# One copy for a slot of k and q, rows six partitions apart, and a reordered start, in a cross-attention kernel

**Profiler page.** The page is one execution under the profiler, slowest core; times in us unless marked ns, Lnnn a source line. Parts: engine busy times, 40 slices in busy tenths (PEclk is TensorE's granted clock), DMA queues, the critical chain, the costliest instruction groups (busy, mean ns, idle before and its releaser), DMA issues.

```text
span 258.7 us, 7970 instructions
## 1 busy us (share of the span) xinstructions
PE 216.3 (84%) x3324; PEld 200.9 (78%) x3324; DVE 173.4 (67%) x377; ACT 123.8 (48%) x269; POOL 86.9 (34%) x100
## 2 busy tenths in 40 slices
PE   0974089759979999999699995999999988699795
PEld 0974069649968988989599895989998987599695
DVE  2683046495799768977687593767896669349661
ACT  3568203128922785378305960278338813541050
POOL 5345121113842085128410751128414511212300
PEclk9998559776999999999979996799999999779999
DMA  6999992006900395049801892059406930100011
GB/s 204 292 208 225 186 160 90 4 8 114 125 7 4 109 179 86 5 136 141 98 3 50 172 127 27 5 159 151 62 4 121 130 44 3 44 0 3 3 41 41
DMA packets 24255, 23.10 MB, mean 89 GB/s; under 512 B 2908, under 2 KB 23964, under 8 KB 24220
## 3 DMA queue, kind: packets, MB, share of 16 engines
q1 hardware_dynamic: 21616, 19.75, 43.7%
q10 hardware_dynamic: 2604, 2.85, 4.5%
HBM read 7.62 MB, written 2.10 MB: 38 GB/s over the span
## 4 chain that ended last, share of the span: by engine, by line
PE 41%; DVE 19%; DMA 15%; SPq 13%; issue 8%; ACT 3%; POOL 1%; ACTq 0%; POOLq 0%; DVEq 0%
PE bank L1049 11%; SPq L341 10%; PE bank L1051 8%; PE bank L1050 8%; DMA k_stack<-part_k 8%; DMA k_stack<-mask_rows 5%; PE bank L1123 4%; DVE mx L813 4%; DVE recip L859 3%; PE scores L1079 3%; DVE g_hi L876 2%; PE bank L1194 2%; DMA col<-in_cols 2%; DVE st L831 1%; PE bank L1066 1%
## 5 line engine op out<-in xcount | busy, mean ns | idle before, releaser
L859 DVE RECIPROCAL recip<-bank 128x256 f32<-128x256 f32 x16 | 28.1, 1754 | 21.3 <-PE bank L1123 21.3
L1049 PE MATMUL bank<-proj_hi,g_hi 128*128 128x256 f32 x128 | 39.0, 304 | 3.7 <-DVE g_lo L878 3.6
L1049 PE MATMUL bank<-z_hi,fc_hi 128*128 128x256 f32 x128 | 38.8, 303 | 2.2 <-DVE z_lo L924 2.2
L1051 PE MATMUL bank<-proj_lo,g_hi 128*128 128x256 f32 x128 | 36.8, 287 | 0.0
L1050 PE MATMUL bank<-proj_hi,g_lo 128*128 128x256 f32 x128 | 36.8, 287 | 0.0
L1051 PE MATMUL bank<-z_lo,fc_hi 128*128 128x256 f32 x128 | 36.4, 284 | 0.0
L1050 PE MATMUL bank<-z_hi,fc_lo 128*128 128x256 f32 x128 | 36.3, 284 | 0.0
L813 DVE TENSOR_REDUCE mx<-scores 128x16 f32<-128x1024 f32 x16 | 19.5, 1221 | 24.4 <-PE scores L1079 24.4
L563 POOL TENSOR_TENSOR o_lo<-o,o_hi 128x256 fp32r<-128x256 f32 x16 | 18.3, 1142 | 46.4 <-ACT o_hi L611 46.4
L549 POOL TENSOR_TENSOR rs<-ve,power 128x1 f32<-128x1 f32 x16 | 9.8, 614 | 62.3 <-DVE ve L839 62.3
L618 ACT ACTIVATE fc_raw<-bank,fc_bias 128x256 f32<-128x256 f32 x64 | 26.5, 468 | 6.4 <-PE bank L1051 6.2
(11 more groups left out here) (121 smaller groups left out, 586.0 us busy)
## 6 DMA issues: line engine op xcount, KB each, us to landing
k_stack<-part_k SPq DMA_DIRECT2D x48, 128.0 KB, 5.0
q_stack<-part_q SPq DMA_DIRECT2D x48, 128.0 KB, 5.8
x_in<-in_x SPq DMA_DIRECT2D x8, 256.0 KB, 3.4
ctx_in<-in_ctx_t SPq DMA_DIRECT2D x7, 256.0 KB, 4.3
out<-y SPq DMA_DIRECT2D x7, 256.0 KB, 2.2
fc_raw<-in_fc_w ACTq DMA_DIRECT2D x1, 1024.0 KB, 10.4
proj_raw<-in_proj_w ACTq DMA_DIRECT2D x1, 1024.0 KB, 15.8
ctx_in<-in_ctx_t ACTq DMA_DIRECT2D x1, 256.0 KB, 4.0
```

What stands on the lines that cost most here:

```text
L859: ve.reciprocal(recip[:], bank7[:, 1, :, :]).then_inc(recip_made, 1)
L1049: mm(out_ap, a_hi, b_hi, start=first, stop=False, skip_group_check=True)
L1051: return mm(out_ap, a_hi, b_lo, start=False, stop=last, skip_group_check=True)
```

**Starting point.**

| | us |
|---|---|
| median of 3 runs | 260.54 |
| lowest, highest | 257.79, 260.97 |
| the profiled execution's own time | 260.51 |
| its span, first to last instruction | 258.7 |
| outside the span | 1.8 |
| busy: TensorE, VectorE, ACT, POOL | 216.3, 173.4, 123.8, 86.9 |
| mean granted TensorE clock | 0.921 |

**Reference program.**

```python
h = layer_norm(x, ln1_w, ln1_b)
q = heads(h @ q_w + q_b); k = heads(ctx @ k_w + k_b); v = heads(ctx @ v_w + v_b)
p = softmax(where(mask, q @ k.T * 0.25, min))     # per sequence and head, 64 x 64
hidden = merge(p @ v) @ cproj_w + cproj_b + x
y = gelu(layer_norm(hidden, ln2_w, ln2_b) @ fc_w + fc_b) @ proj_w + proj_b   # 1024 inner
return hidden + y
```

**Patch.** A slot's rows now stand six partitions apart: row d of slot n is partition 6d + n. q and k stand in one tile (`stack_kq`), their parts in another (`parts`), and one DMA carries a slot of both (256 KB, pieces of 1 KB): 6 copies a group. The mask row goes first. SP loads fc_w before the first mask row, cproj_w and cproj_b behind group 0's copies, proj_w and proj_b behind group 1's. k and q of group 1 use other PSUM banks (bank4, bank5) than groups 0 and 2 (bank0, bank1). q's bias sum stands behind `make_k(0)`, fc's before `make_v(1)`. q and v of group 2 are made in the second step. proj's low part is made by POOL. The maxima are turned in two matmuls of 16 rows instead of one of 32.

```diff
-                sp.dma_start(stacks[g.slot][HD * n:HD * (n + 1), :, :]
-                             .rearrange("r (h m) t -> r h (m t)", m=KC),
-                             part[name, k][g.slot][:].rearrange("p m t -> p (m t)")) \
+            def stack_parts(g):
+                for k in range(PARTS):
+                    sp.wait_ge((k_lead, k_second, k_third)[k], g.count(1, 1))
+                    sp.wait_ge((q_lead, q_second, q_third)[k], g.count(1, 1))
+                    for n in range(SLOTS):
+                        if max(K_SLOTS[n], Q_SLOTS[n]) == k:
+                            k_at, q_at = K_SLOTS[n], PARTS + Q_SLOTS[n]
+                            sp.dma_start(stack_kq[g.slot][n:MASK_ROW:SLOTS]
+                                         .rearrange("r h s t m w -> r (h s) (t m w)"),
+                                         parts[g.slot][:, k_at:q_at + 1:q_at - k_at]
+                                         .rearrange("p s t m w -> p s (t m w)")) \
+                              .then_inc(stacked[g.slot], 16)
...
             # SP, first_step
                 load_ctx(Group(0, 2))
+                load_w("fc", fc_raw, fc_w)
+                sp.wait_ge(mask_ready, 1)
+                sp.wait_ge(stacks_set[0], 16)
+                stack_mask(a)
+                stack_parts(a)
+                load_w("c", w_raw["c"], cproj_w)
+                load_row(cb_rows, cproj_b, cb_loaded)
             # SP, second_step
+                stack_mask(a)
+                stack_parts(a)
+                load_w("proj", proj_raw, proj_w)
+                load_row(pb_rows, proj_b, pb_loaded)
...
             # POOL, second_step
+                pool.wait_ge(bias_ready, 3)
                 x_and_bias(b)
+                third_k(Group(0, 2))
+                third_q(Group(0, 2))
                 rest_of_o(b, 0); rest_of_o(b, 1); row_scale(b, 0); row_scale(b, 1)
+                x_and_bias(a)
+                pool.wait_ge(w_high["proj"], 1)
+                gp.tensor_tensor(proj_lo[:], proj_raw[:], proj_hi[:].bitcast(F32),
+                                 ALU.subtract).then_inc(w_split["proj"], 1)
...
             # ACT, second_step
                 second_k(a); second_q(a); high_of_ctx(Group(0, 2)); scaled_high("fc", ...)
                 keep_maxima(b, 0); stack_maxima(b, 0)
+                keep_v(a, zeroed=True)
+                high_of_z(Group(0, 2))
                 keep_maxima(b, 1); stack_maxima(b, 1)
+                high(w_hi["c"], w_raw["c"], w_high["c"])
+                lead_k(Group(0, 2))
                 exp(b, 0)
+                lead_q(Group(0, 2))
                 exp(b, 1)
+                second_k(Group(0, 2)); second_q(Group(0, 2))
                 o_lead(b, 0); keep_maxima(a, 0); stack_maxima(a, 0); o_lead(b, 1)
+                high(proj_hi, proj_raw, w_high["proj"])
...
             # VectorE, first_step: mask_rows (now 8x512) between variance1(1) and left_k(0)
+                ve.tensor_scalar(mask_rows[:], mask_u8[:].rearrange("g (t w) -> g t w", t=TT)
+                                 .unsqueeze(2).broadcast_to([G, TT, KC, P]), 1.0, -MASKED, ...)
...
             # TensorE, first_step
-                column_sums(bank7[:, 0, 0, 0:KC], w_raw["q"], "ln1_b", range(KC))
                 turn_z(a)
                 make_k(a)
+                column_sums(bank7[:, 0, 0, 0:KC], w_raw["q"], "ln1_b", range(KC))
                 make_q(a)
             # TensorE, second_step, the new order
                 turn_z(a); make_k(a); make_q(a)
+                column_sums(bank7[:, 1, 0, 0:MB], fc_raw, "ln2_b", range(MB))
                 make_v(a, 0); make_v(a, 1); first_score(b)
+                turn_z(Group(0, 2)); make_k(Group(0, 2)); turn_maxima(b, 0); score(b, 1)
+                # cproj's bias (2 matmuls); turn_maxima(b, 1); make_q(Group(0, 2))
                 shift(b, 0); shift(b, 1); weigh(b, 0); first_score(a); weigh(b, 1)
+                make_v(Group(0, 2), 0)
                 turn_maxima(a, 0); project(b, 0, a); score(a, 1)
+                make_v(Group(0, 2), 1)
                 project(b, 1, a)
...
             # full_step on every engine
-                lead_k(a), left_k(a), third_k(a), make_q(a), make_v(a, 0), ...
+                the same, if not first_full(c)
```

More of the change, by code:

```diff
@@ L67 @@
 N_COLS = 14 + MB
-def head_pos(h):
-    return (h % 8) * 2 + h // 8
 class Group:
@@ L346, in stack_mask @@
-            def stack_mask(g):
[L347 to L357, removed]
+            def stack_mask(g):
+                sp.dma_start(k_stack[g.slot][MASK_ROW:MASK_ROW + 1].rearrange("r h t m w -> r h (t m w)"),
+                             mask_rows[g.c:g.c + 1].rearrange("r t m w -> r (t m w)").unsqueeze(1)
+                             .broadcast_to([1, H // KC, KC * GT])) \
+                  .then_inc(stacked[g.slot], 16)
@@ L537, in last_mlp, with third @@
                 keep_hidden(c, 1)
-            def third(g, n, second, stacked, per_load, made):
+            def third(g, n, second, made):
                 pool.wait_ge(second, g.count(1, 1))
-                wait(pool, stacked[g.slot], g.loads(per_load, before=1))
+                wait(pool, stacked[g.slot], g.loads(16 * LOADS, before=1))
                 gp.tensor_tensor(part[n, 2][g.slot][:], rest[n][:], part[n, 1][g.slot][:],
@@ L573, in fetch_table, with lead @@
                 sc.activation(table_scratch[:], one_rows[0:1, 0:1], func)
-            def lead(g, n, made, bank, bias, stacked, per_load, first):
+            def lead(g, n, made, bank, bias, first):
                 act.wait_ge(made, g.count(1, 1))
-                wait(act, stacked[g.slot], g.loads(per_load, before=1))
+                wait(act, stacked[g.slot], g.loads(16 * LOADS, before=1))
                 for m in range(KC):
-                    last = sc.activation(part[n, 0][g.slot][:, m, :], bank[:, m, :], ACT.Identity, bias=bias[:, m:m + 1])
+                    last = sc.activation(part[n, 0][g.slot][:, :, m, :], in_tiles(bank[:, m, :]), ACT.Identity,
+                                         bias=bias[:, m:m + 1])
                 last.then_inc(first, 1)
@@ L816, in maxima @@
                 wait(dve, n_turned, g.count(2, p - 1))
-                lead, rest = [n_parts[p][:, k, :].rearrange("p (i w) -> p w i", w=2) for k in range(N_PARTS)]
+                lead, rest = [n_parts[p][:, :, k, :] for k in range(N_PARTS)]
                 m = mx[p][:].rearrange("p (w i) -> p w i", w=2)
@@ L851, in left @@
                 for m in range(KC):
-                    last = ve.scalar_tensor_tensor(rest[n][:, m, :], bank[:, m, :], bias[:, m:m + 1],
-                                                   part[n, 0][g.slot][:, m, :], ALU.add, ALU.subtract)
+                    last = ve.scalar_tensor_tensor(rest[n][:, :, m, :], in_tiles(bank[:, m, :]), bias[:, m:m + 1],
+                                                   part[n, 0][g.slot][:, :, m, :], ALU.add, ALU.subtract)
                 last.then_inc(rest_made, 1)
@@ L980, in full_step @@
                 normal2(c, 0)
-                left_k(a)
+                if not first_full(c):
+                    left_k(a)
                 normal2(c, 1)
-                left_q(a)
+                if not first_full(c):
+                    left_q(a)
                 rest_of_z2(c)
@@ L1088, in turn_maxima @@
                     pe.wait_ge(n_kept, g.count(2, 1))
-                mm(n_t_ps, n_parts[p][:].rearrange("p k h -> p (k h)"), ident_b[:], start=True, stop=True,
-                   skip_group_check=True).then_inc(n_turned, 1)
+                for m in range(KC):
+                    last = mm(n_t_ps[:, P * m:P * m + P], n_parts[p][:, m, :, :].rearrange("p k h -> p (k h)"), ident_b[:],
+                              start=(m == 0), stop=True, skip_group_check=True)
+                last.then_inc(n_turned, 1)
             def shift(g, p):
@@ L1173, in turn_z @@
                 pe.wait_ge(z_made, a.count(1, 1))
-                if a.c < 3:
-                    wait(pe, q_left, a.c)
-                else:
+                if a.c == 2:
+                    pe.wait_ge(q_left, 1)
+                elif a.c > 2:
                     pe.wait_ge(hid_made, a.count(2, -3))
-                turn(bank1, z).then_inc(z_turned, 1)
+                turn(q_bank(a), z).then_inc(z_turned, 1)
             def turn_z2(c):
```

259 lines of the change are left out of this document (122 added, 137 removed).

**Estimate beforehand.** TensorE was taken to bound the kernel wherever its operands are there in time. Start -5.6, first score to first store -2.3, steady steps -7.6: 258.7 - 15.5 = 243.2, plus 1.8 = 245.0 us; range 238.5 to 253.5.

**After the run.** New time over old: 0.935, so faster.

The changed kernel takes 243.47 us, the median of 4 runs (241.62 to 244.28), against 260.71 of the kernel before on the same chip (257.79 to 260.97): ratio 0.935, 95% interval 0.927 to 0.944. The profiled execution of it took 244.01, with a span of 242.2. The forecast was 245.0, in a range from 238.5 to 253.5.

A forecast was written before the change was run, and what follows sets the result against it.

The forecast's parts named there:

- The forecast A: Whole kernel: the predicted time of 245.0 us, own range 241 to 249, chance 0.60.
- The steady steps: Five full steps: faster copies end waits and clock falls, -8.0, second turn matmul +0.4, together -7.6 us.
- The start: Up to group 0's first score: earlier mask row and copies, first score at 27.9 instead of 33.55, -5.6 us.
- last landing at 22.2 + 3.2 = 25.4: Start: group 0's last stack copy, issued at 22.2, lands 3.2 us later, before TensorE needs it at 27.9.
- The delayed q bias: Start: q's bias sum behind `make_k(0)` makes VectorE's q bias come at 13.1 instead of 10.64, +2.5 us.
- From the first score to the first store: Stretch of 53.5 us before the change: its terms, fc's sums, proj's low part, group 2's work, sum to -2.3.
- Proj's low part: Before the first store: leaving VectorE gives -2.3 (0 to -3.8), made on POOL it costs +1.9 (0 to 4).
- The clock: First score to first store: 14.2 us of TensorE work at the lower level, loss left as is, bounds -5, +3.
- B: Rival: the second step also keeps the full clock, 5 to 6 us more gain, 239; chance 0.12.
- C: Rival: second step gives its gain back through ACT and POOL lists or exclusion, first store near 87, 252.9; chance 0.14.
- D: Rival: copies no faster, 119 GB/s being the rate of any copy inside SBUF, 256 to 260; chance 0.09.
- E: Rival: slower, spread rows or two-source copies take over 2.6 us, full steps' first scores wait, 280; chance 0.05.

The follow-up runs named there:

- experiment 1: Kernel after, one copy a slot kept, but each slot's 16 rows neighbours again: 284.25 us, ratio 1.094.
- experiment 2: Kernel before with one edit, its twelve copies a group write rows six partitions apart: 246.09 us, ratio 0.945.
- experiments 1 and 4: The second of these: kernel after with twelve 128 KB copies a group into 16 neighbouring rows, new issue order kept: 284.57 us, ratio 1.095.
- experiment 7: Kernel after with the two DMAs that set the rows of ones (96 to 98) issued after the casts of context 0 and k_w: 242.30 us, ratio 0.925.
- Experiment 6: Kernel after with proj's low part back on VectorE, in the first full step: 245.22 us, ratio 0.935.
- experiment 11: The kernel of experiment 7 with twelve 128 KB copies, rows six apart, issued as soon as each part of k or q is made: 241.94 us (238.10 to 247.65).

**Why the prediction came out.**

**The forecast A held, 245.0 against 243.47**, and against 244.01 for the execution whose trace is read here.

**The steady steps: right in its cause, 2.1 us too small in size.** -7.6 was forecast, -9.7 measured. That the copies are slow by their narrow strip is shown from both sides: experiment 1 takes 256 KB back to 102 GB/s, experiment 2 brings the kernel before to steps of 24.7. A copy takes somewhat longer than the 1.0 us forecast (210 GB/s is 1.2 us for 256 KB), which the slack covers: the copies end at 116.31 and the score that needs them begins at 120.04, 3.7 us later, near the 4 forecast. (157.82 less 2.5 is 155.3 and not 155.6; the 155.6 is right all the same, as TensorE's own wait of 2.60 ends at 158.22.) The mis-sized term is the floor: 25.0 for an undisturbed step, from one row of before. The five steps of experiment 2, with one turn of the maxima, take 24.5 on average, those of after 24.66. The 0.4 us for the second turn is thus about right: the two scores of a full step begin 3.10 us apart in experiment 2 and 3.15 in after, and there are two turns in a step. The step from 87 wasn't quite undisturbed. TensorE's row in it, from the kernel before, between the halves of proj:

```profile
102.36 0.70 PE L1079 MATMUL scores<-k_stack,q_stack 97*64 97x64 bf16 x32 [0.27 <-issue]
```

Even there the first score began after 0.27 us of idling.

The port rule of the Trainium skill ("SBUF — State Buffer", Door 1: The DMA port swizzle) states 104 to 109 GB/s for 16 neighbouring partitions. The traces agree in the main: 102 to 109 in experiments 1 and 4, and 119 in the earlier trace rows, above the rule's figure, where the measurement decides. With rows 0, 6, ... 90 it was 182 to 210, so the direction of the rule holds there, too. Only this one way of spreading the rows was tried.

**The start: -5.6 forecast, -5.8 measured, by errors that cancel.** First score at 27.9 forecast, 27.71 measured. But the forecast had the stack ready at 25.4 and TensorE as the last, and TensorE was there at 26.6 and waited 1.1 us for the copies. The step that failed is "last landing at 22.2 + 3.2 = 25.4": q's third part was done at 19.26, not 21.5, and the last copy was issued at 20.73, but it took 6.85 us to land (the line in the chain above) instead of 3.2, the least of the earlier trace rows. cproj's loads are issued right behind it, from 21.37 on; whether they held it isn't shown. fc_w came about as forecast, at 16.6 instead of 17 to 19. The second context wasn't among the terms. It was cast at 13.09; experiment 7 shows the two sets of ones as the cause of 2.2 us of it. The delayed q bias was overpriced, +2.5 against 1.7 measured (12.35 less 10.64), since the sums took less behind `make_k` than in front of it. TensorE's timeline of the kernel after:

```profile
11.32 0.99 PE L1206 MATMUL bank<-col,w_raw_q 128*128 128x1 f32 x8
```

The mask rows cost 0.41, not up to 2.1.

**From the first score to the first store: -2.3 forecast, -0.9 measured** (53.5 before, 52.6 after). Proj's low part had -2.3 for VectorE and +1.9 for POOL, -0.4 together. Experiment 6 moves it back, and the first store moves by 0.6, of which 0.5 lie ahead of the first score: the two terms cancel as forecast, but neither price is seen by itself. So the 1.4 us that are missing lie in the terms that weren't tried alone (fc's sums gone, group 2's projections and splits) and in the clock, told below. On POOL the low part takes 4.59 us (5.0 had been put down for it), and beside it the trace shows this:

```profile
55.61 4.59 POOL L514 TENSOR_TENSOR proj_lo<-proj_raw,proj_hi 128x2048 fp32r<-128x2048 f32 x1
...
59.36 0.87 DVE L906 TENSOR_SCALAR ve<-mv 128x2 f32<-128x2 f32 x1
```

Beside 4.59 us of POOL, which end at 60.20, the one VectorE instruction of 2 elements at 59.36 takes 0.87 us, until 60.23. In experiment 6, with no such instruction of POOL beside it, it takes 0.17. It seems to have stood still until POOL's instruction had ended, but nothing waited for it. It has one tensor input, so it isn't the case of two inputs that the forecast named. The low part of g, which the forecast had feared for, ran after both, in 0.69 us instead of the 1.66 of the earlier trace rows.

**The clock: right in the steps, too hopeful before them.** The loss between the first score and the first store was left as it is, at 14.2 us of TensorE's work at the lower level. Now it is 17.3: 6.87 and 6.25 in the two later windows, and 4.19 in this one:

```profile
27.70:31.90 4.20, 4.19 (x47) 4.14 (x48) 1.57 (x3) 0.00 (x0) 0.00 (x0) 0.50 1.14 225
```

Work at half the clock takes twice its time, so the 3.1 us more are a loss of some 1.5 us by estimate, as much as the stretch lacks; no run holds the clock and shows it. The window from 24.6 to 38.2 was cut to 6.9. The falls at 130.4 and 157.7 that had come with the long waits are gone, as the step from 105 on shows; this was part of the -7.6.

**The rivals.** B's gain (clock full in the second step) didn't come. C's delay didn't either. D is refuted by experiments 1 and 2. E didn't occur, but experiment 1 is its case, and E had priced it nearly right: at 102 GB/s a copy of 256 KB takes 2.6 us, for which E gave a wait of 3.5, about 5 us a step and 280 in all. Measured were 3.4 us a wait behind group 0's, steps of 30.0 (150.2 us for five), and 284.25. D's 256 to 260 rested on 2.2 us a copy, and for copies in neighbouring rows issued in the new order it was 24 to 28 us too low. Left out were the small DMAs of the maxima (11.4 us of waits). Had the layout not worked, the time would have stood far outside the range.

**Luck.** The total is closer than its parts: the steps gave 2.1 us more than forecast, the stretch ahead of them 1.4 less, and the start came out by two errors that cancel.

**What to carry to other kernels.**

Look at the share and the rate of a DMA together: a share of 1.0 at half the rate of other transfers points to where it lands, and spreading its rows over the partitions can be worth more than everything that is moved around it. Price a later issue (send when all parts are there) by the slack behind it: with slow copies and a full queue it cost 24 us here; whether it costs anything once the copies are fast, experiment 11 leaves open. Small DMAs on few partitions, issued early, belong into the table of what the first loads wait for.

**What was not expected of the hardware.**

Two DMAs of 48 KB into 3 partitions held up 256 KB and 1 MB loads: the second context was cast at 13.09 with them in front and at 10.92 with them behind, and fc_w landed 9.8 and 7.3 us after its issue. In the kernel before there were four of 24 KB, the last two issued behind the second context (4.07 and 4.84), and the cast came at 10.41; so it isn't their bytes alone. The trace doesn't say which resource they hold.

A copy of 256 KB took as long to issue as one of 128 KB (median 0.61 us here, 0.60 in the earlier trace rows):

```profile
L363 SPq DMA_DIRECT2D stack_kq<-parts x48: 563/612/1698, 15.3 to 186.7; - x48
```

`mask_rows` took 0.41 us for 512 columns where 256 columns had taken 1.06. The traces point to POOL and not to the form. In the kernel before this POOL instruction runs beside it until 17.16, and the mask rows end at 17.30; in experiment 2, which has the same form, POOL's ends at 16.31 and the mask rows take 0.73, until 16.46:

```profile
16.00 1.16 POOL L543 TENSOR_TENSOR part_k<-rest_k,part_k 128x512 bf16<-128x512 f32 x1 [3.28 <-ACT part_k L586]
```
```profile
15.73 0.73 DVE L948 TENSOR_SCALAR mask_rows<-mask_u 8x256 bf16<-8x256 uint8 x1
```

In the kernel after no `third` of POOL runs then. It is the pattern of the instruction at 59.36 above: VectorE ends just after POOL does. No run moves POOL's instruction alone.
